# The guard under the queries' and keys' norms as a reduce over pairs, in place of a tensor-scalar maximum

## What was changed

The sums and the floor lie side by side in `norm2`, which is twice as large; the floor is written once, by VectorE at the start. The guard becomes a maximum over each pair, written to a tensor of its own, from which ScalarE reads.

```diff
-        norm2, rnorm = sb("norm2", [P, 2, 4, 8]), sb("rnorm", [P, 2, 4, 8])
+        norm2, guarded2, rnorm = sb("norm2", [P, 2, 4, 8, 2]), sb("guarded2", [P, 2, 4, 8]), sb("rnorm", [P, 2, 4, 8])
...
-                    nc.scalar.activation(rnorm[:, s % 2, two, :], norm2[:, s % 2, two, :], ACT.Ln).then_inc(logged[which], 1)
+                    nc.scalar.activation(rnorm[:, s % 2, two, :], guarded2[:, s % 2, two, :], ACT.Ln).then_inc(logged[which], 1)
...
                 def set_up():
+                    nc.vector.memset(norm2[:, :, :, :, 1:2], NORM_MIN ** 2).then_inc(S["floor_done"], 1)
...
-                    nc.vector.tensor_reduce(norm2[:, s % 2, c, :], heads(square[:, c, :]), AX_X, ALU.add).then_inc(norm2_done[c // 2], 1)
+                    nc.vector.tensor_reduce(norm2[:, s % 2, c, :, 0], heads(square[:, c, :]), AX_X, ALU.add).then_inc(norm2_done[c // 2], 1)
...
-                    nc.vector.tensor_scalar(norm2[:, s % 2, two, :], norm2[:, s % 2, two, :], NORM_MIN ** 2, None, ALU.max).then_inc(guarded[which], 1)
+                    if s == 0:
+                        dve.wait_ge(S["floor_done"], 1)
+                    nc.vector.tensor_reduce(guarded2[:, s % 2, two, :], norm2[:, s % 2, two, :, :], AX_X, ALU.max).then_inc(guarded[which], 1)
```

More of the change, by code:

```diff
@@ L154, in program @@
         S = {n: sem(n) for n in (
-            "set_up constants_done decayed gamma_done m_mm drive_done scanned m_mixed ln_mean ln_cent ln_sq ln_var ln_logged ln_rstd xa_ready x_in_done "
+            "set_up floor_done constants_done decayed gamma_done m_mm drive_done scanned m_mixed ln_mean ln_cent ln_sq ln_var ln_logged ln_rstd xa_ready x_in_done "
             "split_high split_low table_done scored top_done subtracted exp_done total_done rtotal_done "
```

## The program it belongs to

```python
DEPTH = 6; HEADS = 16; DIM_HEAD = 64; INNER = 1024; WINDOW = 32
def l2norm(t):
    return t / jnp.maximum(jnp.linalg.norm(t, axis=-1, keepdims=True), 1e-12)
def attn_layer(x, Wqkv, qs, ksc, Wo):
    ...
    q = l2norm(q) * qs
    k = l2norm(k) * ksc
    ...
    q = q * cos * scale + rotate_half(q) * sin * scale
    k = k * cos * inv + rotate_half(k) * sin * inv
    out = local_attention(q, k, v)
    ...
    return out @ Wo
for i in range(DEPTH):
    x = attn_layer(shift_tokens(x), Wqkv[i], q_scale[i], k_scale[i], Wo[i]) + x
    x = ffn_layer(shift_tokens(x), ln_g[i], ln_b[i], W1[i], b1[i], W2[i], b2[i]) + x
```

## The kernel as it stood

| | before |
|---|---|
| time, median of 3 | 528.5 us |
| profiled execution: time, span of its slowest core | 530.07 us, 528.1 us |
| busy: TensorE matmul, VectorE, ScalarE, GpSimd | 487.5, 419.8, 426.1, 308.3 us |
| guards: number, min / median / max | 48, 160 / 175 / 1271 ns |
| first and last guard | at 28.2 and 410.7 us |
| ScalarE idle until a guard is done | 7.6 us, 5 times |
| GpSimd idle until the inverse norms are done | 92.1 us, 38 times |

### Profiler output for the unedited kernel

How to read it: one execution, slowest core, us unless ns; L and a number is a source line. 1 busy time by engine, 2 the same in 40 slices (tenths; PEclk the granted TensorE clock), 3 DMA queues, 4 the chain that set the end, 5 groups by cost and what they waited for, 6 DMA issues and landing times. The chain is left out here.

```text
span 528.1 us, 20021 instructions; the slowest of 8 cores (522.7 to 528.1 us)
## 1 busy us (share of the span) xinstructions
PE 487.5 (92%) x7966; PEld 417.8 (79%) x7966; DVE 419.8 (79%) x720; ACT 426.1 (81%) x918; POOL 308.3 (58%) x288
## 2 busy tenths in 40 slices
PE   4758999999999999999999999999999898989995
PEld 1546888999979998899998999889899777755554
DVE  3876899999999989999999999999899654443343
ACT  3455699888988888988898888988787776599995
POOL 6565687855787659776578765787556100006640
PEclk9967999999999999999999999999999999999999
DMA  7937324533445433463433544436332300000000
GB/s 172 210 80 167 98 80 101 125 96 108 74 113 139 112 98 74 113 153 96 106 84 98 153 106 103 78 95 151 87 111 73 97 3 1 1 1 2 0 2 10
DMA packets 28283, 47.14 MB, mean 89 GB/s; under 512 B 5152, under 2 KB 7072, under 8 KB 28192
## 3 DMA queue, kind: packets, MB, share of 16 engines
q1 hardware_dynamic: 28192, 45.87, 35.1%
HBM read 20.29 MB, written 0.13 MB: 39 GB/s over the span
## 5 line engine op out<-in xcount | busy, mean ns | idle before, releaser
L1376 POOL TENSOR_TENSOR qk<-qk,rnorm 128x512 f32<-128x512 f32 x96 | 98.5, 1046 | 92.1 <-ACT rnorm L762 92.1
L1370 POOL TENSOR_TENSOR qk<-products 128x512 f32<-128x512 f32 x96 | 122.2, 1284 | 12.4 <-DVE products L1070 12.3
L1070 DVE TENSOR_TENSOR products<-ps_gg,table 128x1024 f32<-128x1024 f32 x71 | 84.5, 1215 | 0.0
L711 ACT ACT_TABLE_LOAD x53 | 68.0, 1283 | 1.7 <-PEq L1488 0.7
L1389 POOL TENSOR_TENSOR v_block<-v_block 128x514 f32<-128x514 f32 x21 | 24.3, 1157 | 72.4 <-ACT v_block L886 71.3
L1076 DVE TENSOR_REDUCE norm<-square 128x8 f32<-128x512 f32 x96 | 65.0, 678 | 1.4 <-ACT square L753 0.6
L1350 POOL TENSOR_TENSOR w_split<-raw,w_split 128x512 fp32r<-128x512 f32 x36 | 46.1, 1286 | 13.8 <-ACT w_split L735 13.8
L332 PE MATMUL ps_gg<-w_split,xs_high 128*128 128x512 f32 (+1 forms) x139 | 50.0, 360 | 3.7 <-issue 3.2
L334 PE MATMUL ps_gg<-w_split,xs_low 128*128 128x512 f32 (+1 forms) x139 | 45.5, 327 | 2.3 <-issue 2.3
L753 ACT ACTIVATE square<-ps_gg 128x512 f32<-128x512 f32 x71 | 42.3, 595 | 6.2 <-PE ps_gg L334 6.0
L419 PE MATMUL ps_s<-v_block,pT 128*32 128x128 f32 (+1 forms) x1824 | 47.3, 257 | 0.0
(11 more groups left out here) (245 smaller groups left out, 1272.9 us busy)
## 6 DMA issues: line engine op xcount, KB each, us to landing
v_block<-v SPq DMA_DIRECT2D x144, 128.0 KB, 2.4
raw<-in_wqkv SPq DMA_DIRECT2D x42, 256.0 KB, 5.0
tail<-in_tail SPq DMA_DIRECT2D x24, 272.0 KB, 5.0
v_block<-v SPq DMA_DIRECT2D x84, 64.0 KB, 2.0
v_block<-v_block SPq DMA_DIRECT2D x2, 512.0 KB, 10.8
qks<-in_qks SPq DMA_DIRECT2D x6, 128.0 KB, 6.6
tail<-in_last SPq DMA_DIRECT2D x4, 176.0 KB, 3.6
rope<-in_rope SPq DMA_DIRECT2D x1, 512.0 KB, 8.1
```

The lines of the kernel that those rows point to most:

```text
L711: nc.scalar.preload_act_table_set(name)
L1070: nc.vector.tensor_tensor(products[:, c, :, :].rearrange("p k (h e) -> p k h e", e=E), heads(bank_of(s, c)).unsqueeze(1).to_broadcast([P, ...
L1370: nc.gpsimd.tensor_tensor(split(qk[:, c, :]), split(products[:, c, 0, :]), split(products[:, c, 1, :])[:, :, ::-1, :], ALU.add).then_inc(a ...
L1376: nc.gpsimd.tensor_tensor(part, part, rnorm[:, s % 2, c, :].unsqueeze(2).to_broadcast([P, 8, E]), ALU.mult).then_inc(scaled[c], 1)
```

## A guess before measuring

TensorE was taken to set the pace, 2.5% idle. Of 8.0 us saved on VectorE, only 1.5 us, a sixth of TensorE's 9.7 us of gaps, was to count: 528.5 - 1.5 = 527.0 us, range 524.2 to 529.1.

## Timing with the edit

About level: a run takes 0.43% less time than it did.

| | before | after |
|---|---|---|
| time, median of 5 runs each | 528.49 us | 526.16 us (525.75 to 527.1) |
| ratio, 95% interval | 1 | 0.9957 [0.9938, 0.9977] |
| profiled execution: time, slowest core's span | 530.07, 528.1 us | 526.17, 523.9 us |
| mean span of the 8 cores, profiled execution | 525.2 us | 522.0 us |

A forecast was written before the change was run, and what follows sets the result against it.

The forecast's parts named there:

- The hold: 48 guards on VectorE: tensor-scalars from SBUF to SBUF, read as held until GpSimd's instruction ends; mean 344 ns, quiet 0.16 us.
- The cost of the reduce: Each guard as a reduce of 32 elements on VectorE: estimated at 178 ns, if not held.
- VectorE's saving: All 48 guards on VectorE: 48 x (344 - 178) = 8.0 us less VectorE time, if the reduce isn't held.
- a way to a slower kernel: VectorE's SBUF-to-SBUF instructions and ScalarE's copies meet GpSimd's worse: 0.4 us in six layers, 530.9 us; slower by over 0.3%: 0.06.
- The share that reaches the end: TensorE's gaps due to the guard's delay: a sixth, 1.5 us, about a fifth of VectorE's saving.
- TensorE's gaps while guards run: TensorE's idle time over the 388 us with guards: 2.5%, about 9.7 us, many belonging to ScalarE, GpSimd or its own issue.
- a change within 0.3%: Whole kernel's time: stays within 0.3% of before, chance 0.50, against 0.44 for faster by over 0.3%.

## Afterwards

### Why the prediction was near, and which terms missed

**Main cause of the measured outcome.** The kernel got 2.3 us faster because the keys' guard is no longer held behind GpSimd. As a tensor-scalar from SBUF to SBUF it was stretched from 0.17 to up to 1.27 us whenever GpSimd was running, above all in two of the four slots of a layer; the rotation behind it then freed a PSUM bank late and TensorE waited. This is shown by halves: with the reduce for the keys' guard alone the kernel took 526.42 us against 528.57, with the reduce for the queries' guard alone 529.42 us. TensorE's wait for that bank was 4.4 us in the mean of the cores before, 0.2 us after, 0.2 us with the keys' half and 4.5 us with the queries' half. The new tiles alone, with the old operation, took 528.56 us. That the hold of the keys' guard is the cause is shown by this; that all of the gain goes by way of that bank is not, as the last paragraph of this section says.

**The hold was read rightly.** The prediction took the long guards for tensor-scalars held by GpSimd, from one pair of instructions that ended within 0.03 us of each other. All 11 guards that began beside a running GpSimd instruction on the slowest core were held so, and none of 11 after the change. Page "SBUF — State Buffer" of the Trainium skill, section "Who interferes with whom", says that a tensor-scalar can take the ports that VectorE shares with GpSimd and that a tensor-reduce never does on trn2; by that rule the change removes every hold of the guard, and the trace agrees.

**The cost of the reduce was right.** It was estimated at 178 ns from two larger reduces (678 ns for 512 elements, 1211 ns for 1024); it took 184 ns in the mean.

**VectorE's saving was too large, for a neighbour was left out of the sum.** Foretold were 8.0 us, from the slowest core. The guards gave 6.9 us in the mean of the cores, and the subtraction that makes the input's low part, itself held by GpSimd, took 2.8 us of that back; VectorE's whole busy time fell by 3.1 us. That other instructions of VectorE might be held in the guard's place the prediction named only as a way to a slower kernel, at 0.4 us a layer on top of no gain. It happened, at 0.64 us in one slot of each layer, and was outweighed by 1.41 us in the two slots before it.

**The share that reaches the end was the term mis-sized.** TensorE's gaps while guards run were put at 9.7 us, 2.5% of 388 us (the guards of that core run over 382.5 us, from 28.2 to 410.7, which alters 0.1 us; measured between 44 and 413 us were 10.9 us), and the guard was given a sixth of them, 1.5 us. It had 4.2 us of them, 40%; 1.05 us went back to the wait for `xs_low`, and idle time fell by 3.1 us in all. Measured at the end: 2.3 us in the median times. So 527.0 us was foretold and 526.16 us came, within the range of 524.2 to 529.1, but the likelier of the outcomes by the stated chances, a change within 0.3%, did not come: it was 0.43%. The gaps could have been assigned before: the list of TensorE's waits had the products, freed by the instruction right behind the guard, with 3.3 us as its largest entry there.

**VectorE's saving counts by where it lies, and not by a rate.** The prediction let it count only as far as TensorE's gaps come from it. With 8.4 us of short, unheld reduces added the kernel took 526.26 us, as fast as with none. A long hold is not absorbed like that. But the wait for one bank is not the whole measure either: with the old guard moved behind the first of the two rotations TensorE's wait for the bank all but vanished (0.4 us), its idle time in the layers fell from 10.9 to 8.5 us, and the kernel took 529.19 us all the same. The same move with the reduce took 528.06 us, which suggests that the move costs something by itself and that the hold costs about 1.1 us also at that place, an estimate from two intervals that overlap. How the 2.3 us divide between the bank, the gating and maxima further down VectorE's list, and the guard's later result was not settled.

### What to carry to other kernels

A tiny VectorE instruction whose mean duration is twice its median (344 against 175 ns here) may be a held one: look at what GpSimd does in the same moment. If its end follows GpSimd's, give it a form that was never seen held here (a reduce of two elements costs 184 ns against 175), and then look at the next SBUF-to-SBUF instruction on VectorE's list, for it may be held instead. Price such a change by the wait that follows the held instruction in TensorE's list rather than by the busy time saved, and take that price for a guess: it was 4.2 us here for a gain of 2.3, and where the guard was only moved the wait went and the kernel gained nothing.

### What the runs showed of the hardware

- A tensor-scalar of 16 elements per partition is held for as long as GpSimd's tensor-tensor still runs, up to 1.27 us, and ends 0.02 to 0.04 us behind it; the subtraction of two SBUF tensors, 128 elements per partition, ends 0.14 to 0.15 us behind GpSimd's when it is held and took up to 1.21 us on a core of before against 0.28.
- GpSimd's own instructions did not change their length: 1284 and 1282 ns for the additions, 1046 and 1044 ns for the scaling of the heads, before and after; only the 36 subtractions for the weights went from 1286 to 1305 ns.
- Taking one hold away let another grow: of the 23 instructions that make `xs_low` from 20 us on, 1 to 7 took over 0.30 us on the cores before, and 11 on each core after. With the old guard merely moved behind a rotation it was 10 or 11.
- The order of the guard and one rotation on VectorE's list was worth about 1.2 us with no guard held, by an estimate from mean spans (a gain of 2.0 us over the kernel before without the move, of 0.75 with it); the intervals of the two ratios overlap, so that it costs anything is likely and not shown.
